# Unused matmuls placed in TensorE's waits in the first and the last batch

### What does this kernel compute?

```python
x = x + 0.5 * ffn(layernorm(x), w_gate, w_up, w_down)
x = x + attn(layernorm(x), qkv_w, qkv_b, proj_w, proj_b)
x = x + 0.5 * ffn(layernorm(x), w_gate, w_up, w_down)

def ffn(x, w_gate, w_up, w_down):      # int32 weights, scaled by 1/127
    return (silu(x @ wg.T) * (x @ wu.T)) @ wd.T
def attn(x, ...):                      # x is (16, 512, 128)
    q, k, v = qkv(x)                   # q and k rotated
    return softmax(q @ k.T * scale) @ v @ proj_w.T + proj_b
```

### Which lines change?

Three places get matmuls whose results nobody reads. Twelve 128x128 products of the identity with itself run at the start, before the weights are waited for. In front of five steps, two to six matmuls of `ident` with `w_downT` (128x384, f32) are issued: `gate1`, `xT2` and `kT` of the first batch, which write `exp_ps[0]` once the weights are set up, and `xT3` and `gate2` of the last batch, which write `max_ps[0]` once the last row maximum has been read. They stand in TensorE's order between the step's neighbour before and the step.

```diff
+WARM = {("gate1", 0, 0): 2, ("xT2", 0, 0): 6, ("kT", 0, 0): 5, ("xT3", B - 1, 0): 6, ("gate2", B - 1, 0): 2}
...
             pe.wait_ge(ident_ready, 1)
+
+            for k in range(12):
+                nc.tensor.matmul(dense_ps[1][:, 0:P], ident[:], ident[:], start=True, stop=True)
             pe.wait_ge(dequantized, 1)
...
+            def keep_warm(out, n):
+
+                for k in range(n):
+                    nc.tensor.matmul(out[:, 0:HID], ident[:], w_downT[:].rearrange("p j c -> p (j c)"), start=True, stop=True)
+
             def run(st):
                 what, b, x = st
+                if st in WARM:
+                    if b == 0:
+                        pe.wait_ge(weights_ready, 6)
+                        keep_warm(exp_ps[0], WARM[st])
+                    else:
+                        pe.wait_ge(max_done, B * TILES)
+                        keep_warm(max_ps[0], WARM[st])
                 if st in USE:
```

### What did one profiled run look like?

How to read it: one execution, slowest core, us unless ns; L and a number is a source line. 1 busy time by engine, 2 the same in 40 slices (tenths; PEclk the granted TensorE clock), 3 DMA queues, 4 the chain that set the end, 5 groups by cost and what they waited for, 6 DMA issues and landing times. The chain is left out here.

```text
span 1118.7 us, 18497 instructions
## 1 busy us (share of the span) xinstructions
PE 1019.4 (91%) x6349; PEld 484.0 (43%) x6349; DVE 896.5 (80%) x1869; ACT 713.1 (64%) x1351; POOL 526.7 (47%) x574
## 2 busy tenths in 40 slices
PE   4478989999999999999999999999999999898885
PEld 3234334444444444444444444444444444333333
DVE  4567879888888889888988888898888888888413
ACT  1202767667676767677676767676676767676751
POOL 6444555637281845547272836456372717220200
PEclk9665999999999999999999999999999999999986
DMA  2120202020211102020202111020202011110000
GB/s 62 26 54 1 59 18 59 17 56 17 55 27 47 35 26 56 12 55 26 55 18 55 28 35 47 14 59 20 56 17 55 17 44 29 31 41 11 2 10 10
DMA packets 27325, 38.14 MB, mean 34 GB/s; under 512 B 8096, under 2 KB 9760, under 8 KB 27232
## 3 DMA queue, kind: packets, MB, share of 16 engines
q1 hardware_dynamic: 26656, 36.17, 12.4%
q10 hardware_dynamic: 576, 0.79, 0.3%
HBM read 5.34 MB, written 4.19 MB: 9 GB/s over the span
## 5 line engine op out<-in xcount | busy, mean ns | idle before, releaser
L556 DVE TENSOR_REDUCE neg_max<-max_ps 128x1 f32<-128x512 f32 x1024 | 669.0, 684 | 129.7 <-PE max_ps L690 126.3
L485 ACT ACTIVATE probs<-exp_ps 128x512 f32<-128x512 f32 x1024 | 556.5, 597 | 193.9 <-PE exp_ps L678 192.4
L690 PE MATMUL max_ps<-k_op,q_op 32*128 32x512 f32 x1024 | 326.9, 504 | 8.8 <-DVE neg_max L556 7.8
L678 PE MATMUL exp_ps<-q_op,k_op 32*128 32x512 f32 x1024 | 318.6, 497 | 16.9 <-ACT probs L485 16.8
L706 PE MATMUL pv_ps<-probs,v_aug 128*32 128x512 f32 x2048 | 274.5, 608 | 1.2 <-ACT probs L485 1.2
L678 PEld LDWEIGHTS exp_ps<-q_op,k_op 32*128 32x128 f32 x1024 | 127.0, 182 | 256.4 <-ACT probs L485 181.5
L432 POOL TENSOR_SCALAR var_eps<-mean_var 128x4 f32<-128x4 f32 x48 | 11.2, 233 | 291.1 <-DVE mean_var L620 291.1
L690 PEld LDWEIGHTS max_ps<-k_op,q_op 32*128 32x128 f32 x1024 | 129.9, 184 | 28.1 <-DVE neg_max L556 23.3
L736 PE MATMUL dense_ps<-w_downT,hid 128*128 128x128 f32 x768 | 102.4, 284 | 6.1 <-DVE hid L599 4.5
L736 PEld LDWEIGHTS dense_ps<-w_downT,hid 128*128 128x128 f32 x768 | 91.5, 193 | 21.6 <-issue 15.9
L524 ACT ACTIVATE tanh<-dense_ps 128x512 f32<-128x512 f32 x96 | 57.7, 601 | 64.7 <-PE dense_ps L729 62.7
(11 more groups left out here) (114 smaller groups left out, 1112.0 us busy)
## 6 DMA issues: line engine op xcount, KB each, us to landing
q_op<-q_hi SPq DMA_DIRECT2D x128, 64.0 KB
k_op<-k_hi SPq DMA_DIRECT2D x120, 64.0 KB
x_in<-L_attn_x SPq DMA_DIRECT2D x16, 256.0 KB, 2.6
q_op<-q_lo SPq DMA_DIRECT2D x64, 64.0 KB
out<-y_out SPq DMA_DIRECT2D x16, 256.0 KB, 2.0
k_op<-k_lo SPq DMA_DIRECT2D x60, 64.0 KB
q_op<-zeros SPq DMA_DIRECT2D x64, 16.0 KB
q_op<-max_rows SPq DMA_DIRECT2D x64, 16.0 KB
```

What stands on the lines that cost most here:

```text
L485: nc.scalar.activation(probs[:, t, hs, :], exp_ps[n % N_EXP][:], ACT.Exp).then_inc(exp_done, 1)
L556: nc.vector.tensor_reduce(neg_max[x // PAIR_TILES][:, t, 4 * half + hs:4 * half + hs + 1], max_ps[m % N_MAX][:], AX_X, ALU.max, negate=Tru ...
L678: nc.tensor.matmul(exp_ps[n % N_EXP][:], operand["k"][b % 2][head_strip(hs), g, tile(t)], operand["q"][b % 2][head_strip(hs), g, :], start ...
L690: nc.tensor.matmul(max_ps[m % N_MAX][:], operand["q"][b % 2][head_strip(hs), g, tile(t)], operand["k"][b % 2][head_strip(hs), g, :], start ...
```

### What were the times without the change?

| | |
|---|---|
| time, median of 3 runs | 1121.66 us (1121.09 to 1123.1) |
| the profiled execution: own time, span | 1120.56 us, 1118.7 us |
| mean granted TensorE clock | 0.959 |
| PE (matmuls) | 1019.4 us, 91% of the span |
| DVE (VectorE) | 896.5 us, 80% |
| ACT (ScalarE) | 713.1 us, 64% |
| POOL (GpSimd) | 526.7 us, 47% |

### What was predicted before the run?

It took TensorE's half-clock latency in serial chains to bound both ends, and TensorE the middle. The first batch's 4 us (counted from 5) and the last's 1.2 us sum to 5.2 us: 1116.5 us, range 1111.5 to 1121.0.

### Did it help?

Change in run time: -0.42%.

The changed kernel takes 1117.43 us (median of 6 runs, 1116.24 to 1118.75); the kernel before takes 1122.01 us in the same comparison. The ratio is 0.9958 with a 95% interval of 0.9942 to 0.9974, which is 4.7 us less (2.9 to 6.5). The profiled execution of the changed kernel took 1118.75 us, with a span of 1116.8 us. It is the slowest of the six, and its span is only 1.9 us shorter than that of the kernel before: the two traces show the places of the gain, but not its usual size.

The account below looks back on a forecast made before the run.

Parts of the forecast that it names:

- The last batch gains 1.2 us: Last batch: fillers delay xT3 about 0.4 us, its faster transposes give that back, two gates gain 0.65 us each: 1.2 us.
- The first batch gains 5 us if the clock stays up, counted as 4 us: First batch: set-up transposes, gates, xT2, qkv and kT gain 5 us; counted 4 us, as remaining gaps may lower the clock.
- The qkv term: First batch's four qkv products: 4.82 us at half clock, about 2.1 us gained at full, their copies then setting the pace.
- the gap of about 2 us that stays behind the fillers: First batch, between fillers and xT2 or kT: about 2 us idle each, which may let the clock fall again.
- The set-up transposes gain 1.1 us: Start of the first batch: seven set-up transposes at the slow 0.24 us each; a higher clock gains about 1.1 us.
- Two gate stages gain 0.8 us, the transposes of xT2 0.5 us, kT 0.5 us: First batch at full clock: 0.8 us gained in two gate stages, 0.5 us in xT2's transposes, 0.5 us in kT.
- The stretch from 65 us on is shifted, not changed, and the head start is kept: First scores from 65 us still meet half clock; that stretch only shifts, the middle is TensorE-bound, the head start is kept.
- The strongest way to not faster, fillers that stay at half clock and delay xT3 by over 2 us: Six half-clock fillers last 7.4 us, head start dissolves: 1123.5 us; chances 0.14 within 0.2%, 0.07 slower.

### Why was the prediction right, and where its sum was not?

The main cause of the 4.7 us is the granted clock in the two serial chains at the ends of the program. With the unused matmuls (fillers) of the first batch alone the kernel took 1118.83 us against 1121.83 us, 3.1 us less (ratio 0.9972); with those of the last batch alone it took 1120.42 us, 1.7 us less (ratio 0.9985); the whole change has a ratio of 0.9958. With as many unused matmuls in the same places, but of eight columns each, it took 1120.61 us (ratio 0.9986, interval up to 1.0), and the transposes of both chains had their half-clock durations again (1.09 us for four, where full fillers gave 0.63 us); the last batch needed 17.03 us from its last normalized input to the end, against 17.01 us before and 15.20 us with the change. That interval touches the one of the whole change (0.9942 to 0.9974), so it is these rows more than the median that show it. So the gain is the clock that a busy array is granted, not the order or the waits of the added instructions.

The prediction of 1116.5 us, from a sum of 5.2 us, was near the measured 1117.43 us, in part by luck: it counted about 0.9 us too much for the first batch and 0.6 us too little for the last. Its terms one by one:

- *The last batch gains 1.2 us.* Right in mechanism, too small in size: it gains 1.81 us from VectorE's `x_hat` to the end, 17.01 us before and 15.20 us after. The prediction let the six fillers before xT3 delay it by 0.4 us. They took 5.36 us and ended as their successor became ready, so the 0.46 us that the four transposes gained was kept, and two gate stages gained 0.67 us each.
- *The first batch gains 5 us if the clock stays up, counted as 4 us.* By the runs with these fillers alone it is 3.1 us. In the profiled execution the first row maximum came 2.15 us earlier. The qkv term is the one that failed there: 2.1 us were forecast for it, and qkv took 0.64 us longer (5.46 us against 4.82 us). The prediction had named the reason as a risk, the gap of about 2 us that stays behind the fillers. The gap was 2.49 us, the clock fell right after it, and all of qkv ran at half. In three traces with this gap qkv took 5.46, 5.46 and 4.51 us; with three more fillers the gap was 0.55 us and qkv took 3.01 us. The 4.82 us that the prediction took for half clock were not wholly that: the last products ran after the clock had risen at 40 us, and four products wholly at half take 5.46 us. The median of the kernel shows no gain from the closed gaps, though: 1117.1 us, the same ratio of 0.9958.
- *The set-up transposes gain 1.1 us.* The gate stage began 1.18 us earlier, but 0.70 us of that is not the change: the first set-up transposes began at 8.90 us before and at 8.20 us after, when the weights had landed and been converted, and a kernel without the fillers at the start began them at 8.23 us. About 0.5 us remain for the clock: the last seven still took 1.70 us, the slow rate. That differs from run to run: in two other traces whose program is the same up to there they took 0.93 us, and the time from the first set-up transpose to the first gate was 5.36 us, against 6.24 us in the profiled changed kernel and 6.72 us before, a gain of 1.36 us. So the forecast 1.1 us lies within what the runs gave.
- *Two gate stages gain 0.8 us, the transposes of xT2 0.5 us, kT 0.5 us.* Measured were 0.86, 0.46 and 0.46 us, the last up to the copy that waits for kT's four transposes.
- *The stretch from 65 us on is shifted, not changed, and the head start is kept.* This step does not hold run by run. TensorE had half clock from 76 to 88 us in the changed kernel's trace and a spell of full clock in that of the kernel before; ten reductions of row maxima took 10.02 us against 8.33 us, and a lead of 2.05 us became one of 0.36 us. Over seven traces those ten took 8.3 to 8.5 us wherever that window had a granted clock of 0.64, and 10.0 us wherever it had 0.50, whether the first batch had working fillers or not. On the whole the head start seems to be kept all the same: the first reduction of row maxima came at 57.62 to 59.35 us in three traces with these fillers and at 61.02 to 62.70 us in three without them or with eight-column ones, 3.0 us apart on the mean, and the median gain of the first batch's fillers is 3.1 us. No run follows the lead from there to the end. An attempt to hold the clock there, with seven more unused matmuls in a wait at 63 us, did not reach that stretch (0.50 again) and took 1116.16 us, not told apart from the change.
- *The strongest way to not faster, fillers that stay at half clock and delay xT3 by over 2 us.* It did not happen: the clock rose under the six fillers.

The Trainium skill, page "TensorE: Matmul & The Clock Gate", section "What's actually happening", says that the array's default is the throttled state and that activity releases it. This case's traces agree: after 6.36 us of idle time the four transposes of xT2 ran at the slow rate (1.09 us), after six full fillers and 2.49 us of idle time at the fast one (0.63 us), and behind as many fillers of eight columns at the slow one again (1.09 us).

What stays open is why a run gets its spell of full clock between 76 and 88 us, or fast set-up transposes, and another doesn't; no experiment here set it.

### What carries over to other kernels?

Where TensorE alternates with other engines in a serial chain, look at the granted clock of that stretch before its busy share: unused matmuls in the idle time can be worth several microseconds (4.7 us here), if they end by the time the next real matmul becomes ready. An idle gap of 2.5 us at their end lost qkv's gain here, but a step that gets faster shortens the kernel only if what follows was waiting for it: with the gap closed qkv took 2.45 us less in the traces, VectorE then held TensorE up for 2.01 us, and the median shows no gain (1117.1 against 1117.43 us). A profiled pair can misplace such a gain, since the clock later in the program differs from execution to execution; parts run alone, with a dozen runs each, add up here within their intervals (3.1 and 1.7 us against 4.7 us) where two traces don't. When a trace of a further change looks faster, compare first the rows ahead of the added instructions, which may differ by chance: here they made 0.85 us. Fillers are only fillers if they keep the array busy: as many matmuls of eight columns did nothing that could be told from noise.

### What did the runs show of the hardware?

An unchanged first batch differs between executions: the first reduction came at 61.49 us in the kernel before and at 62.70 us in a kernel that differs from it only in the last batch; with the change it came at 59.34, 59.35 and 57.62 us in three kernels that are the same up to there. The seven set-up transposes took 1.70 us in two traces with the fillers at the start and 0.93 us in two others. The Trainium skill, page "TensorE: Matmul & The Clock Gate", section "What's actually happening", reports the like: the number of slow matmuls before the clock rises differs from run to run of one kernel.

A busy TensorE can stay at half clock for long: from 76 to 88 us its matmuls covered 10.11 of 12 us in the changed kernel at a granted clock of 0.50 throughout. Most of them are score matmuls of 32 rows and the qkv products of the second batch, with waits between them.

The granted clock of a profile can read 1.00 at the start of a trace whatever the rate: in the kernel whose only fillers are in the last batch it reads 1.00 from 14 to 20 us, where a gate matmul took 0.63 us, and the same matmul took 0.40 us later at the same reading. There the durations of equal rows tell the clock, not the column.
